# Row scores and column scores of two heads on the two halves of TensorE's rows, and maxima split on GpSimd

## What was changed

In the second attention the stacked queries are kept without the zeros. Row scores of head h use the 64 rows of their own head, and column scores in the same slot are those of head h^1 (the neighbour in the stack), on the other 64 rows; the matmuls of the two alternate, and the one that takes the maximum off uses 64 rows too. Queries are copied by one VectorE copy of 128 partitions where there were two of 64. The five small steps that split the maxima of eight heads move from VectorE to GpSimd, and write two copies of each part. The zeroing of the query buffers goes.

In the first attention the values are weighed, and the output projected, for two pairs of heads at a time in every second slot; the turned probabilities have four buffers instead of two, the weighed values go through one copy of 512 columns instead of two of 256, and both steps stand a slot later.

```diff
-        pT = sb("a_pT", [P, 2, 2, COLS])
+        pT = sb("a_pT", [P, 4, 2, COLS])
         nmax, den, rden = sb("a_nmax", [P, 2, 2, 2]), sb("a_den", [P, 2, 2, 2]), sb("a_rden", [P, 2, 2, 2])
-        oT = sb("a_oT", [P, 2, SEQ])
+        oT = sb("a_oT", [P, 2, 2, SEQ])
...
-        TURN_LAG, WEIGH_LAG, OUT_LAG, H_AT = 2, 3, 4, 3
+        TURN_LAG, WEIGH_LAG, OUT_LAG, H_AT = 2, 4, 5, 3
+        TWOS = PAIRS // 2
...
                 def weigh_values(b, p, c):
-                    n = times(pe, b, PAIRS)
-                    pe.wait_ge(pTa_ok, n + (c + 1))
-                    pe.wait_ge(pTv_ok, n + (c + 1))
+                    n, n2 = times(pe, b, PAIRS), times(pe, b, TWOS)
+                    pe.wait_ge(pTa_ok, n + (c + 2))
+                    pe.wait_ge(pTv_ok, n + (c + 2))
                     if c == 0:
                         pe.wait_ge(va_ok, times(pe, b, 2) + 2)
                         pe.wait_ge(vv_ok, times(pe, b, 2) + 2)
-                    wait(pe, oT_ok, n + c)
-                    for w in range(WIN):
-                        for g in range(2):
-                            r = slice(g * HD, (g + 1) * HD)
-                            mm = pe.matmul(b_o[r, w * P:SEQ], vals[:, p, w, c * P + g * HD:c * P + (g + 1) * HD],
-                                           pT[:, c % 2, g, 2 * w * P:2 * w * P + (2 - w) * P], start=(w == 0), stop=(w == 1),
-                                           skip_group_check=True)
+                    wait(pe, oT_ok, n2 + c // 2)
+                    for k in (c, c + 1):
+                        for w in range(WIN):
+                            for g in range(2):
+                                r = slice(g * HD, (g + 1) * HD)
+                                mm = pe.matmul(b_o[r, (k % 2) * SEQ + w * P:(k % 2 + 1) * SEQ],
+                                               vals[:, p, w, k * P + g * HD:k * P + (g + 1) * HD],
+                                               pT[:, k % 4, g, 2 * w * P:2 * w * P + (2 - w) * P], start=(w == 0), stop=(w == 1),
+                                               skip_group_check=True)
                     mm.then_inc(o_ps, 1)
 
                 def project_out(b, c):
-                    pe.wait_ge(oT_ok, times(pe, b, PAIRS) + (c + 1))
+                    pe.wait_ge(oT_ok, times(pe, b, TWOS) + (c // 2 + 1))
                     if c == 0:
                         wait(pe, s_ok, b)
-                    for w in range(WIN):
-                        mm = pe.matmul(b_attn[:, w * P:(w + 1) * P], oT[:, c % 2, w * P:(w + 1) * P], m.w_out[:, c, :],
-                                       start=(c == 0 and w == 0), stop=(c == PAIRS - 1), skip_group_check=True)
+                    for k in (c, c + 1):
+                        for w in range(WIN):
+                            mm = pe.matmul(b_attn[:, w * P:(w + 1) * P], oT[:, (c // 2) % 2, k % 2, w * P:(w + 1) * P], m.w_out[:, k, :],
+                                           start=(k == 0 and w == 0), stop=(k == PAIRS - 1), skip_group_check=True)
                     mm.then_inc(attn_ps, 1)
 
...
                             scores(b, j)
                         at = late(b, j, WEIGH_LAG, heads, before)
-                        if at:
+                        if at and j % 2 == 0:
                             weigh_values(at[0], p if j >= WEIGH_LAG else 1 - p, at[1])
...
                         at = late(b, j, OUT_LAG, heads, before)
-                        if at:
+                        if at and j % 2 == 1:
                             project_out(*at)
...
                 def keep_outT(b, c):
-                    n = times(v, b, PAIRS)
-                    v.wait_ge(o_ps, n + (c + 1))
-                    wait(v, attn_ps, n + (c - 1))
-                    v.tensor_copy(oT[:, c % 2, :], b_o[:, 0:SEQ]).then_inc(oT_ok, 1)
+                    n = times(v, b, TWOS)
+                    v.wait_ge(o_ps, n + (c // 2 + 1))
+                    wait(v, attn_ps, n + (c // 2 - 1))
+                    v.tensor_copy(oT[:, (c // 2) % 2].rearrange("p k t -> p (k t)"), b_o[:]).then_inc(oT_ok, 1)
...
-        Q_COLS, K_COLS = HEADS * SEQ, PAIRS * SEQ
-        qT = [free[:, p * Q_COLS:(p + 1) * Q_COLS].rearrange("p (j r t) -> p j r t", r=2, t=SEQ) for p in range(2)]
+        Q_COLS, K_COLS = PAIRS * SEQ, PAIRS * SEQ
+        qT = [free[:, p * Q_COLS:(p + 1) * Q_COLS].rearrange("p (j t) -> p j t", t=SEQ) for p in range(2)]
         kT = [free[:, 2 * Q_COLS + p * K_COLS:2 * Q_COLS + (p + 1) * K_COLS].rearrange("p (j t) -> p j t", t=SEQ) for p in range(2)]
...
-                def rows(b, p, b16, h):
+                def rows_may_start(b, b16, h):
                     if h % 8 == 0:
-                        pe.wait_ge(turned_v, times(pe, b, 4) + (2 + h // 4))
+                        pe.wait_ge(turned_v, times(pe, b, 2) + (1 + h // 8))
                         pe.wait_ge(turned_a, times(pe, b, 2) + (1 + h // 8))
                     wait(pe, max_ok, b16 + (h - 1))
-                    for w in range(WIN):
-                        k = pe.matmul(b_rows[h % 2][:, w * SEQ:(w + 1) * SEQ], qT[p][:, h // 2, h % 2, w * P:(w + 1) * P], kT[p][:, h // 2, :],
-                                      start=True, stop=True)
-                    k.then_inc(s_ps, 1)
+
+                def rows(p, h, w):
+                    r = slice(h % 2 * STACK, (h % 2 + 1) * STACK)
+                    return pe.matmul(b_rows[h % 2][:, w * SEQ:(w + 1) * SEQ], qT[p][r, h // 2, w * P:(w + 1) * P], kT[p][r, h // 2, :],
+                                     start=True, stop=True)
 
...
-                def columns(b, p, b16, h):
-                    if h % HALF == 0:
-                        pe.wait_ge(maxT_ok, times(pe, b, 2) + (1 + h // HALF))
-                    if h >= 2:
-                        pe.wait_ge(p_ok, b16 + (h - 1))
-                    out = b_cols[h % 2]
-                    for w in range(WIN):
-                        pe.matmul(out[:, w * SEQ:(w + 1) * SEQ], kT[p][:, h // 2, w * P:(w + 1) * P], qT[p][:, h // 2, h % 2, :],
-                                  start=(w == 0), stop=False, skip_group_check=True)
-                    pe.matmul(out.rearrange("p (w t) -> p w t", w=WIN), m.pick[:, h % HALF, :], across(maxT[:, h // HALF, :], WIN),
-                              start=False, stop=True, skip_group_check=True).then_inc(st_ps, 1)
+                def columns_may_start(b, b16, i):
+                    if i % HALF == 0:
+                        pe.wait_ge(maxT_ok, times(pe, b, 2) + (1 + i // HALF))
+                    if i >= 2:
+                        pe.wait_ge(p_ok, b16 + (i - 1))
+
+                def columns(p, h, w):
+                    r = slice(h % 2 * STACK, (h % 2 + 1) * STACK)
+                    pe.matmul(b_cols[h % 2][:, w * SEQ:(w + 1) * SEQ], kT[p][r, h // 2, w * P:(w + 1) * P], qT[p][r, h // 2, :],
+                              start=(w == 0), stop=False, skip_group_check=True)
+
+                def less_max(h):
+                    r = slice(h % 2 * STACK, (h % 2 + 1) * STACK)
+                    pe.matmul(b_cols[h % 2].rearrange("p (w t) -> p w t", w=WIN), m.pick[r, h % HALF, :],
+                              across(maxT[r, h // HALF, :], WIN), start=False, stop=True, skip_group_check=True).then_inc(st_ps, 1)
 
...
@@ -1293,9 +1300,18 @@
                     b16 = times(pe, b, HEADS)
                     for h in range(HEADS):
                         if with_rows:
-                            rows(b + 1, 1 - p, b16 + HEADS, h)
+                            rows_may_start(b + 1, b16 + HEADS, h)
                         if with_columns:
-                            columns(b, p, b16, h)
+                            columns_may_start(b, b16, h)
+                        for w in range(WIN):
+                            if with_rows:
+                                k = rows(1 - p, h, w)
+                            if with_columns:
+                                columns(p, h ^ 1, w)
+                        if with_rows:
+                            k.then_inc(s_ps, 1)
+                        if with_columns:
+                            less_max(h ^ 1)
 
...
-                            act.activation(pT[:, h % SLOTS].rearrange("p w t -> p (w t)"), b_cols[h % 2], ACT.Exp).then_inc(p_ok, 1)
+                            act.activation(pT[:, (h ^ 1) % SLOTS].rearrange("p w t -> p (w t)"), b_cols[(h ^ 1) % 2], ACT.Exp).then_inc(p_ok, 1)
...
+                def split_max(b, half):
+                    n = times(g, b, 2 * MAX_STEPS)
+                    heads, parts = nmax[:, :, half * HALF:(half + 1) * HALF], max_parts[:, half]
+                    g.wait_ge(max_ok, times(g, b, HEADS) + (half + 1) * HALF)
+                    wait(g, maxT_ps, times(g, b, 2) + (half - 1))
+                    g.sem_inc(gate_in, 1)
+                    for k in range(MAX_STEPS + 1):
+                        if k:
+                            g.wait_ge(chain_m, n + (half * MAX_STEPS + k))
```

(97 more changed lines are left out.)

## The computation

```python
# first attention: 16 heads of 64, windows of 128, 32 chosen tokens (idx, by a score of each token)
ll = jnp.einsum('bhnqd,bhnkd->bhnqk', qw, kw) * scale
ll = jnp.where(cm, ll, NEG).reshape(B, H, S, W)
lg = jnp.einsum('bhsd,bhgd->bhsg', q, kg) * scale
lg = jnp.where(gmask, lg, NEG)
attn = jax.nn.softmax(jnp.concatenate([ll, lg], axis=-1), axis=-1)
o = jnp.einsum('bhnqk,bhnkd->bhnqd', a_loc, vw).reshape(B, H, S, HD)
o = o + jnp.einsum('bhsg,bhgd->bhsd', attn[..., W:], vg)
return x + jnp.einsum('bse,ed->bsd', o, w_out)

# second attention: 16 heads of 8, over all 256 tokens of a sequence
q, k = _rmsnorm(q, q_norm_w), _rmsnorm(k, k_norm_w)
attn = jnp.einsum('bnhd,bmhd->bhnm', q * scale, k)
attn = jax.nn.softmax(attn, axis=-1)
out = jnp.einsum('bhnm,bmhd->bnhd', attn, v).reshape(B, N, C)
return out @ proj_w.T + proj_b
```

## The kernel as it stood

| what | value |
|---|---|
| median of three runs | 2569.9 us |
| the profiled execution: its time, and the span of the core | 2571.92 us, 2569.9 us |
| mean granted clock of TensorE | 0.967 |
| stretch 100 to 1100 us (first attention), 1000 us: PE, DVE, ACT, POOL busy | 1000.00, 803.79, 668.45, 417.64 us |
| granted clock there | 1.00 |
| stretch 1700 to 2100 us (second attention), 400 us: PE, DVE, ACT, POOL busy | 356.96, 352.85, 320.08, 188.42 us |
| granted clock there | 1.00 |
| VectorE reductions of query-key squares there (one a sequence) | 17 |

### Its profile

The page is one execution under the profiler, slowest core; times in us unless marked ns, Lnnn a source line. Parts: engine busy times, 40 slices in busy tenths (PEclk is TensorE's granted clock), DMA queues, the critical chain, the costliest instruction groups (busy, mean ns, idle before and its releaser), DMA issues. The chain is left out here.

```text
span 2569.9 us, 57561 instructions
## 1 busy us (share of the span) xinstructions
PE 2249.2 (88%) x16717; PEld 1547.1 (60%) x16717; DVE 2012.2 (78%) x4930; ACT 1574.4 (61%) x4232; POOL 1109.8 (43%) x1827
## 2 busy tenths in 40 slices
PE   2999999999999999998989578898888889956665
PEld 1777777777777777776646345555555555534444
DVE  6788887788888878875545478888888888759997
ACT  2666666666666666664323258778878877734443
POOL 1444444444444444446611344444444444235665
PEclk9999999999999999999989779999999999988888
DMA  7200000000000000000122100000000000000000
GB/s 223 79 1 0 0 0 0 0 0 0 0 0 0 0 0 0 0 1 32 50 73 74 36 7 7 5 6 6 4 6 6 4 6 4 2 0 17 14 14 21
DMA packets 49546, 44.87 MB, mean 17 GB/s; under 512 B 6528, under 2 KB 40512, under 8 KB 49472
## 3 DMA queue, kind: packets, MB, share of 16 engines
q1 hardware_dynamic: 42256, 29.65, 3.9%
q0 software_dynamic: 6016, 13.64, 1.8%
q10 hardware_dynamic: 1200, 0.67, 0.1%
HBM read 24.02 MB, written 19.92 MB: 17 GB/s over the span
## 5 line engine op out<-in xcount | busy, mean ns | idle before, releaser
L484 POOL TENSOR_TENSOR a_probs<-a_probs,a_rden 128x256 f32<-128x256 f32 (+1 forms) x512 | 412.2, 826 | 643.7 <-DVE a_rden L524 643.7
L445 ACT ACTIVATE a_probs<-a_masked,a_nmax 128x128 f32<-128x128 f32 (+1 forms) x1024 | 450.5, 448 | 1.2 <-DVE a_nmax L518 1.2
L1613 DVE TENSOR_REDUCE q_nmax<-ps 128x2 f32<-128x512 f32 x512 | 346.0, 687 | 49.4 <-PE ps L1230 45.6
L513 DVE TENSOR_TENSOR a_masked<-ps,a_mask 128x768 f32<-128x768 f32 x256 | 244.9, 957 | 157.8 <-PE ps L363 148.2
L431 ACT ACTIVATE a_qkT<-ps 128x512 f32<-128x512 f32 x256 | 152.9, 597 | 324.9 <-PE ps L353 324.9
L1384 ACT ACTIVATE gate_up<-ps 128x512 f32<-128x512 f32 x512 | 294.2, 596 | 54.9 <-PE ps L1255 49.1
L518 DVE TENSOR_REDUCE a_nmax<-a_masked 128x2 f32<-128x256 f32 (+1 forms) x512 | 259.1, 548 | 8.9
L1230 PE MATMUL ps<-pool_a 128*128 128x256 bf16 x1024 | 199.6, 277 | 74.7 <-DVE q_nmax L1613 62.9
L363 PE MATMUL ps<-a_qkT 64*128 64x128 f32 (+1 forms) x2048 | 237.4, 350 | 1.4 <-ACT a_qkT L431 1.4
L387 PE MATMUL ps<-a_pT,pool_a 128*64 128x256 f32 (+1 forms) x2048 | 222.9, 338 | 1.7 <-DVE a_pT L530 1.2
L373 PE MATMUL ps<-ident,a_probs 128*128 128x128 f32 x1536 | 209.7, 273 | 0.1
(11 more groups left out here) (270 smaller groups left out, 4770.0 us busy)
## 6 DMA issues: line engine op xcount, KB each, us to landing
sorted_x<-pool_a SPq DMA_DIRECT2D x5, 1024.0 KB, 9.9
e_x<-sorted_x SPq DMA_DIRECT2D x80, 64.0 KB, 1.8
sorted_y<-e_y POOLq DMA_DIRECT2D x40, 128.0 KB, 2.2
gate_up<-in_gate_up SPq DMA_DIRECT2D x1, 4096.0 KB, 13.6
out<-f_o SPq DMA_DIRECT2D x32, 128.0 KB, 1.8
sorted_x<-b_rows,slot POOLq DMA_INDIRECT x64
sorted_x<-pool_a SPq DMA_DIRECT2D x16, 64.0 KB, 1.5
q_y_rows<-sorted_y,q_at POOLq DMA_INDIRECT x64, 2.6
```

Of the source, the lines that this page charges most:

```text
L445: e = act.activation(probs[:, c % 2, g, part], masked[:, c % 2, g, part], ACT.Exp, bias=nmax[:, c % 2, w, g:g + 1], accum_out=den[:, c % 2 ...
L484: g.tensor_tensor(part, part, spread(rden[:, c % 2, w, :], (w + 1) * P), ALU.mult).then_inc(p_ok, 1)
L513: v.tensor_tensor(masked[:, c % 2], b_s[:, :, 0:COLS], across(row, 2), ALU.add).then_inc(masked_ok, 1)
L1613: v.tensor_reduce(nmax[:, :, h], b_rows[h % 2].rearrange("p (w t) -> p w t", w=WIN), AX.X, ALU.max, negate=True).then_inc(max_ok, 1)
```

## Timing with the edit

The kernel needs nearly the same time, 0.26% more.

The changed kernel takes 2577.6 us (2575.96 to 2580.25, ten runs) against 2571.1 us for the kernel before in the same runs: ratio 1.0026, 95% interval 1.0017 to 1.0036. The profiled execution spans 2574.2 us.

What follows compares the result with a forecast made beforehand. TensorE was taken to bound the first attention and nearly the second, with VectorE just behind. From 2570 us, 32 off the first and 53 off the second gave 2485 us, range 2435 to 2540.

Steps and rivals of the forecast that it cites:

- 2538 by the sum: First attention: the starting 2570 us less the 32 us forecast to be saved there.
- 53 was forecast: Second attention: 2.1 us for some 30 sequences, 63 us, less a guessed 10 us for GpSimd's chain.
- one floor, ScalarE's 18.8 us a sequence: Second attention: ScalarE's time of 18.8 us a sequence, taken as a floor that would not be reached.
- The 3.5 us of overlap a sequence, less 2.7 us for changes of tile shape: Second attention: side-by-side scores save 0.22 us in 16 slots; shape changes around eight steps cost 2.7; 0.8 us stays.
- TensorE as the bound of the second attention: Second attention: TensorE close to the bound, VectorE just behind, each waiting for the other.
- a guess of 10 us: Second attention: 10 us off the gain for GpSimd's chain to the queries' norm, which does not shrink with the slots.
- Relief of VectorE: Second attention: VectorE loses 3.6 of 20.8 us; row scores' 2.2 us waits for it mostly go, 1.3 us a sequence taken.
- 32 us in the first attention: First attention: slots without weighing save a tile-shape change, 0.25 us, 4 times a sequence for 32 sequences.
- The strongest rival for slower: Second attention: shape changes of 0.5 us or more, GpSimd maxima delaying sums; loses 2 us a sequence, 2600 us; slower 0.09.

## Afterwards

### Why the prediction of a 3% gain was wrong

**The main cause.** The change makes the score matmuls of the second attention, 80 of some 205 matmuls a sequence, use 64 of the array's 128 rows, and with that TensorE's granted clock no longer stays at 1.00. From 1700 to 2100 us it was 1.00 before and 0.91 after, with stretches at 0.50 in nearly every sequence: from 1902.5 to 1909.3 us it was 0.51, and 16 matmuls that weigh the values took 1.93 us that take 1.07 at full clock. Built up one step at a time, the kernels show its price. The kernel before takes 2571.3 us. With the first attention's part alone it takes 2560.5. With the maxima moved to GpSimd as well, still on full rows, 2539.8. With half tiles, and the single copy of queries and second copy of each part of the maxima that go with them, but nothing side by side, 2598.4. With the matmuls side by side, which is the changed kernel, 2577.6. So the steps are worth -10.8, -20.7, +58.6 and -20.8 us, and three gains of 52.3 us are eaten by the one loss.

That nearly all of the 58.6 us are the clock's is shown in two ways. In the 2598.4 us kernel a sequence of the same instructions takes 23.26 us where the clock is 1.00, 24.49 where it is 0.93 and 25.7 to 25.9 where it is 0.87; in the 2539.8 us kernel, on full rows, the clock is 1.00 in all of the steady part and a sequence takes 23.12 us. At full clock the two differ by 0.14 us a sequence, which is some 4 us over 31 of them, an estimate. And the changed kernel with 16 useless matmuls a sequence put into an idle time of TensorE got faster: by 13.9 us (2563.7) with 64-row matmuls, by 32.4 us (2545.2, clock 1.00) with 14 of the 16 on 128 rows. Time in which TensorE works or idles does not explain it alone. The kernel before was busy for 21.26 of 23.85 us with waits of up to 1.1 us, and its clock stayed at 1.00; the 2598.4 us kernel was busy for 20.67 of 23.26 us at full clock, 89% as well and with waits of up to 1.1 us, and its clock fell in most sequences. The two fillings stand in the same idle time and differ only in the rows used. Idle time has a part in it all the same, as the filling with 64-row matmuls gained 13.9 us, with the clock from 1700 to 2100 us at 0.94 after 0.91. Why the rows count is open, and nothing but half and full rows was tried.

**The clock was taken as given.** The profile before had a granted clock of 1.00 in both attentions, and the prediction priced everything at it. That is the step that turned the gain into a loss; it had no term for the clock. But at full clock the forecast of 2485 us would have missed too. Of the 92.6 us between it and 2577.6, the clock took at least the 32.4 us that full-row filling gave back, the first attention fell short by about 22 (2560.5 us measured, 2538 by the sum), and the second by at most 38 (15.3 us gained from 2560.5 to 2545.2, where 53 was forecast). The second failed step is in that last term: the prediction named one floor, ScalarE's 18.8 us a sequence, and overlooked one at some 23.1 us.

**The 3.5 us of overlap a sequence, less 2.7 us for changes of tile shape.** The overlap is real: four score matmuls take 0.23 us instead of 0.44. The changes of shape cost TensorE some 0.10 us each way; in the sequence from 1577.07 us they stand in eleven places, not eight, which makes 2.2 us, an estimate. But at full clock neither term reaches the end. A sequence takes 23.12 us with full rows one after the other, 23.26 us with half tiles one after the other, and 23.14 us with half tiles side by side. In the last two TensorE is busy for 20.67 and 18.54 us, and these 2.1 us less of work shorten the sequence by 0.12 us. Gaps of 0.17 to 0.33 us stand between the groups of the first attention, and in the second the 0.10 us each way were nearly all off the path. The overlap paid 20.8 us in all (2598.4 to 2577.6 us), and by the sequences at full clock some 4 us of that at most came without the clock's help (0.12 us over 31, an estimate). That the rest comes from less work in stretches at the lower clock is argued, not shown.

**TensorE as the bound of the second attention.** The prediction had TensorE close to the bound, with VectorE just behind, each waiting for the other. The trace reads otherwise: the squares of the norm go from TensorE to ScalarE, VectorE, twelve steps on GpSimd (some 4.6 us, 1895.45 to 1900.06), VectorE again and then in turns through ScalarE and GpSimd to the stacks, whose turning frees the banks for the next projection. With less work on TensorE the same chain of hands stays: VectorE's wait for GpSimd at the norm rose from 9.2 to 19.3 us over 17 sequences, it was 18.2 us too with the maxima back on VectorE, and 11.3 us with nothing side by side. The prediction had a guess of 10 us for this and took it off the gain; it should have capped the gain. That the sequence stops at some 23.1 us, whatever TensorE saves, is measured; that this chain sets it is read from the trace and not tried by shortening it.

**Relief of VectorE.** 1.3 us a sequence was claimed for TensorE's waits for VectorE that would go. The move of the maxima to GpSimd alone gave 0.75 us (23.87 to 23.12), 20.7 us in the whole, and halved these waits, from 32.5 to 16.1 us in 400 us: the right sign and mechanism, half the size. With half tiles the same move was worth 31.2 us, and the kernel with the maxima on VectorE took 2608.8 us at a clock of 0.87.

**32 us in the first attention.** This was to come from weighing two pairs at a time, with one change of tile shape less in two slots. It gave 10.8 us. The change was saved, but at less than its price: two slots' scores and weighing take 0.86 + 1.45 + 0.85 = 3.16 us from start to start, before 2 x (0.86 + 0.80) = 3.32 us, so 0.16 us where 0.25 was taken, and 20 us in all, an estimate. The rest probably went into a new wait, which was not tried alone: where no output projection stands ahead of the scores, they wait for ScalarE's copy of q and k, 36.7 us in 71 weight loads between 300 and 900 us, where the whole kernel before had 4.0 us of such waits.

**The strongest rival for slower.** It put a loss, to 2600 us, on dear changes of tile shape and on the split maxima on GpSimd. Both are ruled out: at full clock a sequence on half tiles is 0.14 us longer than one on full rows, and the maxima on GpSimd are a gain, of 20.7 us on full rows and 31.2 on half tiles. That slower came out as this rival said is luck, as its reasons were others.

### What to carry to other kernels

Before you pack small matmuls onto part of the array, or take work off TensorE in a stage that others pace, ask what the granted clock will do: here the packing gave back 20.8 us where the half tiles had cost 58.6, and moving five tiny steps between engines alone was worth twice the first attention's whole change. Read the clock by stage after each change, and compare units of the same instructions at different clocks in one run; that prices the clock without another kernel. If the clock wavers while TensorE waits, try full-row matmuls even with zeros in them, or fill the wait with full-row work whose result is overwritten: here the two came to 2539.8 and 2545.2 us, against 2577.6.

### What the runs showed that was not expected

- Zeros in the operands were not waste: full-row matmuls over half zeros kept the clock at 1.00, half-row matmuls that take the same time (four score matmuls one after the other: 0.44 and 0.45 us at full clock) let it fall to 0.91 (2539.8 against 2598.4 us).
- 16 useless matmuls a sequence made the kernel 32.4 us faster when 14 of them used all rows, and 13.9 us when none did.
- A fall of the clock lasts for a stretch, not for a moment: 6.8 us at 0.51 followed an idle time of 1.88 us, and one sequence in a run could be free of it (23.14 us) while the next had it (24.78 us).
- Four groups of weighing matmuls a sequence on 32-column tiles take 1.07 us each in the kernels before and after at full clock (the first at 1704.68 us before and at 1578.52 us after); the tile shape of their neighbours, full or half, made no difference to them.
